# Attention in a four-stage block: other PSUM banks for scores, maxima and values, and another order on TensorE

### What is the reference?

```python
x = x + jnp.tanh(g_xattn[1]) * _L1_xattn_ref(_layernorm(x, axis=-1), ctx_512, ctx_512)

qh = q.reshape(B, S, KV, G, D).transpose(0, 2, 3, 1, 4)
kh = k.reshape(B, S, KV, D).transpose(0, 2, 1, 3)
vh = v.reshape(B, S, KV, D).transpose(0, 2, 1, 3)
scores = jnp.einsum('bkgsd,bktd->bkgst', qh, kh) / scale
weights = jax.nn.softmax(scores, axis=-1)
out = jnp.einsum('bkgst,bktd->bkgsd', weights, vh)
```

### What was edited?

The transposed scores get two pairs of banks, 2 and 3, 4 and 5, and PE issues them one step ahead. The maxima have two banks, 0 and 1. The values product has bank 6 alone, and its copy comes one step earlier. The tray moves to bank 7. Within a step PE's order becomes transposed scores, one max unit, values product, the other max unit, transposes. The second logits' two halves go to banks 1 and 2, as bank 2 alone is no longer free.

```diff
+        LFBANK = (1, 2)
...
-        QBANK = (4, 3, 4, 3)
+        QBANK = (4, 7, 4, 7)
...
-                sc.activation(oq[:, qi % 2], bank[6 + qi % 2], ACT.Copy).then_inc(oq_saved, 1)
+                sc.activation(oq[:, qi % 2], bank[6], ACT.Copy).then_inc(oq_saved, 1)
...
-                sc.activation(ex[:, step % 3], psum[:, 4:6, :].rearrange("p g (j s) -> p (g j) s", j=2), ACT.Exp,
+                sc.activation(ex[:, step % 3], psum[:, 2 + 2 * (step % 2):4 + 2 * (step % 2), :].rearrange("p g (j s) -> p (g j) s", j=2), ACT.Exp,
                               scale=SCORE_SCALE).then_inc(exp_done, 1)
...
-                if step % 4 == 1 and step > 4:
+                if step % 4 == 0 and step:
                     save_oq(step // 4 - 1)
...
-                    flip(bank[2][:, n * E:(n + 1) * E], cwT[:, n * P:(n + 1) * P],
+                    flip(bank[LFBANK[h]][:, n * E:(n + 1) * E], cwT[:, n * P:(n + 1) * P],
...
-            def bank3_free():
+            def tray_free():
...
-                if gs >= 3:
-                    pe.wait_ge(max_done, gs - 2)
+                if gs >= 2:
+                    pe.wait_ge(max_done, gs - 1)
                 for jj in range(2):
                     j = 2 * jp + jj
-                    last = pe.matmul(bank[gs % 3][:, jj * S:(jj + 1) * S],
+                    last = pe.matmul(bank[gs % 2][:, jj * S:(jj + 1) * S],
...
-                if step:
-                    pe.wait_ge(exp_done, step)
+                if step >= 2:
+                    pe.wait_ge(exp_done, step - 1)
...
-                        last = pe.matmul(bank[4 + gi][:, jj * S:(jj + 1) * S],
+                        last = pe.matmul(bank[2 + 2 * (step % 2) + gi][:, jj * S:(jj + 1) * S],
...
-                if step % 4 == 0 and qi >= 2:
-                    pe.wait_ge(oq_saved, qi - 1)
+                if step % 4 == 0 and qi:
+                    pe.wait_ge(oq_saved, qi)
...
-                        last = pe.matmul(bank[6 + qi % 2][at:at + QW, gp * S:(gp + 1) * S],
+                        last = pe.matmul(bank[6][at:at + QW, gp * S:(gp + 1) * S],
...
-            for gs in range(8, 15):
+            for gs in range(8, 14):
                 s_mm(gs)
             st_mm(0)
-            for gs in range(15, 16):
-                s_mm(gs)
+            s_mm(14)
+            st_mm(1)
+            s_mm(15)
             for step in range(NSTEP):
                 b, k = step // STEPS, step % STEPS
-                if step:
-                    st_mm(step)
+                if step and step + 1 < NSTEP:
+                    st_mm(step + 1)
                 ahead = 8 * (step // 4 + 2) + 2 * (step % 4)
                 if ahead < 32 * NB:
                     s_mm(ahead)
-                    s_mm(ahead + 1)
                 if step >= 1:
                     av_mm(step - 1)
+                if ahead < 32 * NB:
+                    s_mm(ahead + 1)
...
-                                 bank[gs % 3].rearrange("p (j t) -> p j t", j=2), AX.X, ALU.max).then_inc(max_done, 1)
+                                 bank[gs % 2].rearrange("p (j t) -> p j t", j=2), AX.X, ALU.max).then_inc(max_done, 1)
```

More of the change, by code:

```diff
@@ L634, in q_save @@
                 sc.wait_ge(qT_ready, u + 1)
-                src = bank[QBANK[u] if u < 4 else 3]
+                src = bank[QBANK[u] if u < 4 else 7]
                 sc.activation(qS[:, 4 * jh:4 * jh + 4, n * P:(n + 1) * P],
@@ L1020, in q_flip @@
                 if u >= 4:
-                    bank3_free()
+                    tray_free()
                 elif u >= 2:
@@ L1025, in q_flip @@
                     src = q_tok[:, n % 2, 4 * jh + jj].rearrange("p g c -> p (g c)")
-                    to = bank[QBANK[u] if u < 4 else 3]
+                    to = bank[QBANK[u] if u < 4 else 7]
                     flip(to[:, jj * P:(jj + 1) * P], src, qT_ready if jj == 3 else None)
@@ L1046, in max_flip @@
                 pe.wait_ge(max_done, 8 * (mq + 1))
-                bank3_free()
+                tray_free()
                 for st in range(2):
-                    flip(bank[3][0:QH, st * P:(st + 1) * P],
+                    flip(bank[7][0:QH, st * P:(st + 1) * P],
                          row_max[:, 2 * b + st, 2 * q:2 * q + 2].rearrange("p j g -> p (j g)"),
@@ L1092, in o_flip @@
                 pe.wait_ge(oq_saved, qi + 1)
-                bank3_free()
-                ot = bank[3].rearrange("p (s j h c) -> p s j h c", s=2, j=2, h=2)
+                tray_free()
+                ot = bank[7].rearrange("p (s j h c) -> p s j h c", s=2, j=2, h=2)
                 for st in range(2):
@@ L1404, in route_sigmoid @@
                     ve.wait_ge(logits_ready, 3 + h)
-                    ve.tensor_tensor(s, bank[2][:, a * E:b * E].rearrange("p (n e) -> p n e", e=E),
+                    ve.tensor_tensor(s, bank[LFBANK[h]][:, a * E:b * E].rearrange("p (n e) -> p n e", e=E),
                                      over(router_bias.unsqueeze(1), [P, b - a, E]), ALU.add).then_inc(lmax_ready, 1)
@@ L1514, in save_max @@
                     ve.wait_ge(mrow_in, 32 * (mq - 1))
-                ve.tensor_scalar(neg_mT[:, mq % 2], bank[3][0:QH, 0:S], -1.0, None, ALU.mult).then_inc(mT_saved, 1)
+                ve.tensor_scalar(neg_mT[:, mq % 2], bank[7][0:QH, 0:S], -1.0, None, ALU.mult).then_inc(mT_saved, 1)
             def add_o(qi):
@@ L1520, in add_o @@
                 ve.wait_ge(ot_ready, qi + 1)
-                ot = bank[3].rearrange("p (s i c) -> p s i c", s=2, c=QW)
+                ot = bank[7].rearrange("p (s i c) -> p s i c", s=2, c=QW)
                 step(ve.reciprocal(o_rec[:], ot[:, :, :, HD]))
```

### Where does the old version spend its time?

The page is one execution under the profiler, slowest core; times in us unless marked ns, Lnnn a source line. Parts: engine busy times, 40 slices in busy tenths (PEclk is TensorE's granted clock), DMA queues, the critical chain, the costliest instruction groups (busy, mean ns, idle before and its releaser), DMA issues.

```text
span 711.7 us, 11375 instructions
## 1 busy us (share of the span) xinstructions
PE 582.3 (82%) x3663; PEld 451.3 (63%) x3663; DVE 423.8 (60%) x1037; ACT 216.8 (30%) x427; POOL 138.1 (19%) x132
## 2 busy tenths in 40 slices
PE   5765103999999999906779699898889999999997
PEld 3454002888888888705334345444679999899986
DVE  4852500233323333337876977987578888888887
ACT  2644001333333333311344546754521111111110
POOL 1210673000000000054431000011322222222220
PEclk9855555999999999955565858986799999999999
DMA  9999223233223323232110000000034444443442
GB/s 330 433 396 369 74 103 104 74 97 98 89 90 97 97 89 92 66 96 59 50 45 28 1 2 3 3 3 15 19 107 140 141 146 134 133 133 133 133 134 87
DMA packets 43875, 79.07 MB, mean 111 GB/s; under 512 B 5659, under 2 KB 32443, under 8 KB 43068
## 3 DMA queue, kind: packets, MB, share of 16 engines
q1 hardware_dynamic: 30876, 60.92, 25.4%
q10 hardware_dynamic: 9888, 9.24, 3.8%
q0 software_dynamic: 3072, 8.39, 3.7%
HBM read 56.51 MB, written 21.89 MB: 110 GB/s over the span
## 4 chain that ended last, share of the span: by engine, by line
PE 71%; DVE 12%; POOL 6%; ACT 5%; issue 4%; DMA 2%; SPq 0%; DVEq 0%; ACTq 0%
PE psum L919 13%; PE psum L947 13%; PE psum L707 10%; PE psum L868 8%; PE psum L861 6%; PE psum L1084 4%; POOL xs_scratch L389 4%; PE psum L1064 4%; PE psum L887 4%; PE psum L889 4%; ACT ex L670 3%; DVE row_max L1507 2%; DVE x L1389 2%; PE psum L1038 2%; DMA router<-in_router 1%
## 5 line engine op out<-in xcount | busy, mean ns | idle before, releaser
L1507 DVE TENSOR_REDUCE row_max<-psum 128x2 f32<-128x512 f32 x128 | 81.5, 684 | 19.8 <-PE psum L1038 19.7
L670 ACT ACTIVATE ex<-psum 128x1024 f32<-128x1024 f32 x64 | 65.5, 1024 | 65.9 <-PE psum L1064 64.8
L367 POOL TENSOR_TENSOR w_lo<-w_raw,w_hi 128x512 fp32r<-128x512 f32 x34 | 53.1, 1563 | 148.2 <-ACT w_hi L512 148.2
L1368 DVE TENSOR_TENSOR act<-gated,psum 128x96 f32<-128x96 f32 x63 | 16.0, 255 | 92.0 <-ACT gated L611 92.0
L402 POOL DMA_INDIRECT yk<-ys_scratch,slot_of x32 | 31.5, 983 | 198.8 <-DMA ys_scratch<-yb 189.7
L1378 DVE COPY actT<-psum 128x256 f32<-128x256 f32 x63 | 26.8, 425 | 70.4 <-PE psum L707 70.4
L512 ACT ACTIVATE w_hi<-w_raw 128x512 fp32r<-128x512 f32 x34 | 21.5, 632 | 154.6 <-PE psum L947 154.6
L868 PE MATMUL psum<-w_c,xTb 128*128 x252 | 65.8, 384 | 0.0
L707 PE MATMUL psum<-ident,xg 128*128 128x128 f32 x126 | 24.8, 280 | 43.7 <-DMA xg<-xs_scratch 43.7
L1038 PE MATMUL psum<-kS,qS 32*128 32x256 f32 x256 | 44.1, 377 | 14.8 <-DVE row_max L1507 14.4
L707 PE MATMUL psum<-ident,k_tok 128*128 128x128 f32 x128 | 28.5, 384 | 33.3 <-DVE k_tok L1501 20.7
(11 more groups left out here) (197 smaller groups left out, 1143.0 us busy)
## 6 DMA issues: line engine op xcount, KB each, us to landing
cwB<-cw_scratch SPq DMA_DIRECT2D x31, 512.0 KB, 4.0
w_e<-in_we SPq DMA_DIRECT2D x4, 2560.0 KB, 22.3
w_raw<-in_w SPq DMA_DIRECT2D x34, 256.0 KB, 3.8
xs_scratch<-yb ACTq DMA_DIRECT2D x1, 8064.0 KB, 69.2
xg<-xs_scratch SPq DMA_DIRECT2D x63, 128.0 KB, 2.2
ys_scratch<-yb SPq DMA_DIRECT2D x63, 128.0 KB, 1.7
w_c<-in_wc SPq DMA_DIRECT2D x2, 3072.0 KB, 26.0
out_x<-x SPq DMA_DIRECT2D x4, 256.0 KB, 2.4
```

The lines of the kernel that those rows point to most:

```text
L367: pool.tensor_tensor(w_lo[:, slot, :], w_raw[:, slot, :], w_hi[:, slot, :].bitcast(F32), ALU.subtract).then_inc(wlo_done, 1)
L670: sc.activation(ex[:, step % 3], psum[:, 4:6, :].rearrange("p g (j s) -> p (g j) s", j=2), ACT.Exp, scale=SCORE_SCALE).then_inc(exp_done, 1)
L1507: ve.tensor_reduce(row_max[:, 2 * b + st, 2 * jp:2 * jp + 2, g], bank[gs % 3].rearrange("p (j t) -> p j t", j=2), AX.X, ALU.max).then_inc( ...
```

### How fast was the old version?

| what | value |
|---|---|
| time, median of 3 runs | 725.11 us (724.42 to 725.54) |
| the profiled execution's own time | 713.5 us |
| its span | 711.7 us |
| mean granted clock of PE | 0.842 |
| busy: PE, DVE, ACT, POOL | 582.3, 423.8, 216.8, 138.1 us |

### What happened to the run time?

Slower: a run takes 8.5% more time than it did.

| what | before | after |
|---|---|---|
| time, median of 10 runs each | 717.96 us (706.91 to 725.54) | 768.78 us (768.06 to 776.28) |
| ratio of the times | | 1.085, 95% interval 1.080 to 1.090 |
| the profiled execution's span | 711.7 us | 772.6 us |
| from the first to the last transposed score | 336.0 to 489.3 us, 153.3 us | 342.7 to 543.0 us, 200.3 us |
| mean granted clock of PE in that stage | 0.72 | 0.52 |

The kernel became slower by 8.5%, above the forecast range of 714 to 730 us. The kernel before itself varies between some 707 and 728 us from execution to execution, and the ratios compare with its fastest ones; so medians and stage lengths are named beside them.

The account below looks back on a forecast made before the run. The prediction took PE as the attention's limit at half clock, and at full clock a ring of scores and exponentials waiting for each other. 4.5 us off and 2 on made 2.5 less: 722.6 us, range 714 to 730.

Parts of the forecast that it names:

- ring between scores and exponentials: Attention at full clock: a step's scores and the previous step's exponential wait for each other; opening this saves 6%, 4.5 us.
- I estimate 0.08 us per step: Half-clock attention steps: overlap of max-score matmuls with transposed scores lost to the new order, about 25 steps, 2 us more.
- some 75 us of the stage are at the higher level: Attention stage, about 337 to 490 us: time at the higher clock, on which the 4.5 us gain was counted.
- two max banks as the brake: Attention: max-bank waits eat the gain, 0.19 us overlap lost on 25 half-clock steps, 730 us; slower by over 0.2%: chance 0.28.

### Why was the prediction wrong?

The forecast was 722.6 us, 2.5 less than before: 4.5 off for a ring between scores and exponentials that the second pair of banks opens, 2 on for overlap that the new order of TensorE loses. The kernel went to 768.78 us, a ratio of 1.085 (1.080 to 1.090).

**The main cause is the order of TensorE within a step,** with the second of the two max units (the scores for the row maxima) moved behind the values product. That order alone, put on the kernel before with its old banks, took 763.61 us; the changed kernel with that order alone undone took 725.19 us. From the first to the last transposed score, the attention stage, the kernel before takes 153.3 us, the order alone 198.4, the changed kernel 200.3, the changed kernel with the order undone 149.6.

**Failed: "I estimate 0.08 us per step".** The step of the forecast asked only how far two groups of matmuls overlap at their seam (0.19 us). What the traces show is a block: matmuls with 32-row operands, between the values product and the transposes, take about 0.73 us at half clock from start to start, whether there are two or eight, as long as no row group (one of the four bands of 32 rows on which such an operand can lie) has more than two; where a group has four it is 1.15 us. The new order cuts one block in two wherever transposes follow the max unit that now stands alone behind the values product, in 38 steps by the program. 38 times 0.72 is 27 us, not 2. The forecast also missed that the new order puts four matmuls on one group in nine blocks more than before, 4 us at 0.41 us each. The Trainium skill's page "TensorEngine Tiling (Array Packing)", section "Key Properties", says: "Mode switching requires drain". The traces agree that a short block has a part which its matmuls don't account for: two lone matmuls took 0.72 us, while two more on a group added only 0.41. The page "TensorE: Matmul & The Clock Gate" of the Trainium skill, section "The mechanism" of its part on packing, says that weight loads overlap running matmuls only where the row groups differ; eight matmuls in 0.74 us on four groups and in 1.15 us on two agree with that.

**Failed: "some 75 us of the stage are at the higher level".** The forecast let the clock stay where it was, and said only that a shift could move the time either way. The kernel before ran at half clock in its first steps and after each long wait for the maxima, and came back to 1.00 in between. The changed kernel kept 0.50 from the first transposed score up to about 530 us. By the mean clocks, 0.72 over 153.3 us and 0.52 over 200.3, some 67 us of the stage were at the higher level before and some 8 after. By the transposed scores alone (four matmuls a step), two stretches of the kernel before, in us, with PE's and the weight loads' busy time and count, clock, DMA share and GB/s:

```profile
407.00:431.00 24.00, 6.79 (x36) 4.43 (x36) 0.50 0.01 2
431.00:475.00 44.00, 12.48 (x96) 7.39 (x94) 0.93 0.01 3
```

A step took 24.00 / 9 = 2.67 us at the lower level and 44.00 / 24 = 1.83 us nearly all at the higher. At that rate the 59 us lost from the higher level cost some 27 us, as an estimate. 31 us of blocks and 27 of clock make 58, near the 56.4 us for which TensorE was busy longer in the stage (188.5 us against 132.1); it was idle for 9.4 us less, which leaves the 47.0 us that the stage grew. The two aren't separate causes: with the order of the kernel before and the changed banks, and only the heads chosen so that every step has its matmuls on two row groups, the clock's mean was 0.52, the stage took 183.9 us and the kernel 755.67 us, against 0.78, 149.6 and 725.19 without that choice. Nor does the split as such keep the clock down: with the pair of max units still split, but the second behind the transposes and with the row groups apart, the clock's mean was 0.71 and the kernel at 743.01 us; the same place with groups shared gave 0.52 and 763.55 us. In both pairs of runs the clock went with the row groups. What in the stream of instructions lifts the clock the runs don't separate.

**Not shown: the gain from the ring.** The forecast held that at full clock a step waits for the exponential of the step before, and that a second pair of banks for the transposed scores, issued a step ahead, takes 4.5 us off. With the order undone and these changes kept, TensorE's matmuls and weight loads sat idle ahead of the transposed scores until the exponential for 10.4 us in place of 21.4, so the ring opened in part. But the pace at full clock didn't rise: from 440 to 460 us, both at 1.00, that run started 46 of the transposed scores and the kernel before 48. Its stage was 3.7 us shorter, near the 4.5, but at a mean clock of 0.78 against 0.72 and in one trace of each; the nearness may be luck. The whole time shows no gain: 725.19 us beside 722.23 for the kernel before, a ratio of 1.017 (1.006 to 1.028).

That run's attention also began later (347.0 us against 336.0). So did that of the order alone on the old banks (343.9 us), where nothing is changed ahead of the attention, so the banks needn't be the reason. Behind the attention the two traces with the old banks took 222.4 and 221.8 us, the six with the changed banks 224.6 to 229.6; the banks' part in that wasn't tried by itself.

**The rival of the forecast, two max banks as the brake (730 us):** not what happened. The changed kernel's TensorE waited for the maxima for 12.2 us, against 13.6 before. Such waits were longer in one run in which TensorE was quick again: 28.8 us with the split pair behind the transposes on separate row groups, against 17.6 with the pair together.

### What carries over to other kernels?

Before moving a matmul in TensorE's program, read its blocks: runs of instructions that use the array in the same way, start to start, and the busiest row group in each; here two matmuls put between two other kinds cost as much at half clock as a block of eight. When TensorE is busy for all of a stretch at the lower clock, a longer step can cost twice, once in the step and once because the clock no longer rises. A change that holds several parts is worth trying part by part: here the order cost nearly all of it, and the banks 2.8% at the most, the upper end of the ratio with the order undone. Whether heads that keep the row groups apart in every step would speed up the kernel with the order undone wasn't tried.

### What did the runs show of the hardware?

A busy share of 10.00 in 10 us didn't raise the granted clock: the changed kernel had it from 440 to 520 us, with 53 to 67 instructions in each 10 us, at 0.50 (1.2 GHz). The kernel before rose to 1.00 (2.4 GHz) at about 431 us, after 75 and 72 instructions in the two 10 us ahead, at a busy share of 9.91. The number of instructions doesn't tell the two apart either: with the heads chosen so that neighbouring matmuls share row groups, 70 to 74 in each 10 us from 470 to 510 us, busy for 10.00, stayed at 0.50. And the heads that two neighbouring groups of matmuls use, with everything else the same, moved the kernel from 725.19 to 755.67 us, ratios of 1.017 and 1.062 to the kernel before.
